# Projections of an attention and FFN layer: key and value chunks in turn, the first x tile ahead of the weights, weight and token sums split around the last totals

### What does this kernel compute?

```python
def _layernorm(x, axis=-1, eps=1e-5):
    m = jnp.mean(x, axis=axis, keepdims=True)
    v = jnp.var(x, axis=axis, keepdims=True)
    return (x - m) / jnp.sqrt(v + eps)

# attention: 16 heads of 128, ring over 4 shards = plain softmax attention over all 4096 tokens
q = hidden_states @ wq.T + bq
k = hidden_states @ wk.T + bk
v = hidden_states @ wv.T + bv
attn = softmax(q k^T / sqrt(128)) v
attn @ wo.T + bo

# ffn: W1, W3 are 8192x2048, W2 is 2048x8192; fwht is the normalised Walsh-Hadamard transform
hidden = fwht(silu(x @ W1.T) * (x @ W3.T))
out = hidden @ W2.T

# layer, x is (2, 4096, 2048) float32
x = x + _layernorm(attn_ref(_layernorm(x)))
x = x + _layernorm(ffn_ref(_layernorm(x)))
```

### Which lines change?

The order of the chunks becomes key, value, key, value in groups 0 to 2, and in the last group the chunk of queries and keys comes first and the four value chunks after it. The first value weights are asked for only when the first x tile has landed, and come in two halves with a semaphore each, so that the direct values are computed by halves of 256 columns. Two of the three small constant loads move behind six x tiles. Norms and transposes of the next group are made two at a time in key chunks only, and x tiles are loaded two ahead at key chunks. The four sums of weights are split in two before and two after the last total of the chunk before, and the sums of token quarters for the next group are put around the last totals of the last unit of a group. The first `VB` buffer of the attention is loaded one chunk before the projections end. The functions called are in the diff.

```diff
--- before.py
+++ after.py
@@ -26,8 +26,8 @@
 
 
 
-CHUNKS = ([(n, kind, i) for n in range(3) for kind in "kv" for i in range(4) if (n, kind, i) != (0, "v", 0)]
-          + [(3, "v", i) for i in range(4)] + [(3, "qk", 0)])
+CHUNKS = ([(n, kind, i) for n in range(3) for i in range(4) for kind in "kv" if (n, kind, i) != (0, "v", 0)]
+          + [(3, "qk", 0)] + [(3, "v", i) for i in range(4)])
 NC = len(CHUNKS)
 DUOS = [(c, i) for c, (n, kind, x) in enumerate(CHUNKS) for i in range(2 if kind == "v" else 1)]
 ND = len(DUOS)
@@ -242,6 +242,7 @@
         return stack.enter_context(nc.semaphore(name))
 
     with stack:
+        s_id = sem("s_id")
         s_const = sem("s_const")
         s_memset = sem("s_memset")
         s_x = [sem(f"s_x{i}") for i in range(6)]
@@ -252,7 +253,7 @@
         s_std = sem("s_std")
         s_dve = sem("s_dve")
         s_xn = sem("s_xn")
-        s_rawv = sem("s_rawv")
+        s_rawv = [sem(f"s_rawv{i}") for i in range(2)]
         s_vp = sem("s_vp")
         s_vpe = sem("s_vpe")
         s_stv = sem("s_stv")
@@ -266,7 +267,7 @@
         s_st = [sem(f"s_st{i}") for i in range(2)]
         s_km = [sem(f"s_km{i}") for i in range(2)]
         s_vb = [sem(f"s_vb{i}") for i in range(2)]
-        s_rq = sem("s_rq")
+        s_rq = [sem(f"s_rq{i}") for i in range(2)]
         s_rk = sem("s_rk")
         s_bS = sem("s_bS")
         s_pj = sem("s_pj")
@@ -355,6 +356,11 @@
             n, kind, i = CHUNKS[c]
             return (n == 0 and kind == "k") or (n == 1 and kind == "v")
 
+        def left(e, kind, i):
+
+            c = CHUNKS.index((0 if kind == "k" else 1, kind, i))
+            e.wait_ge(s_ws[c % 2], ws_total[c])
+
         def raw_free(e, c):
             if c >= 2:
                 chunk_done(e, c - 2)
@@ -363,7 +369,7 @@
 
         def store_done(e, c):
 
-            e.wait_ge(s_st[c % 2], 16 * (c // 2 + 1))
+            e.wait_ge(s_st[c % 2], 16 * sum(1 for z in range(c + 1) if z % 2 == c % 2 and CHUNKS[z][1] != "qk"))
 
         def up_weights(e, f):
             if f == 0:
@@ -378,7 +384,9 @@
 
             @block.gpsimd
             def _(e):
-                e.dma_start(out=raw[1][:, :], in_=wvb[0]).then_inc(s_rawv, 16)
+                e.wait_ge(s_x[0], 16)
+                for f in range(2):
+                    e.dma_start(out=raw[1][:, f * 4096:(f + 1) * 4096], in_=wvb[0, :, f * 4096:(f + 1) * 4096]).then_inc(s_rawv[f], 16)
                 for c, (n, kind, i) in enumerate(CHUNKS):
                     if c == 0:
                         e.wait_ge(s_x[5], 16)
@@ -396,13 +404,13 @@
                             e.dma_start(out=raw[c % 2][:, :], in_=wvb[i]).then_inc(s_raw[c % 2], 16)
                     if c == POS[3]:
                         chunk_done(e, POS[3] - 1)
-                        e.dma_start(out=qraw[0][:, :], in_=wqb[1]).then_inc(s_rq, 16)
+                        e.dma_start(out=qraw[0][:, :], in_=wqb[1]).then_inc(s_rq[0], 16)
                 for b in range(2, NB, 2):
                     if b == 2:
                         chunk_done(e, NC - 1)
                     else:
                         e.wait_ge(s_pj, 7 * (b - 1))
-                    e.dma_start(out=qraw[1][:, :], in_=wqb[b // 2 + 1]).then_inc(s_rq, 16)
+                    e.dma_start(out=qraw[1][:, :], in_=wqb[b // 2 + 1]).then_inc(s_rq[b // 2 % 2], 16)
                     if b < 10:
 
                         for z in range(4):
@@ -441,9 +449,7 @@
 
             @block.sync
             def _(e):
-                e.dma_start(out=sb_ident[:, :], in_=consts[:, 0:128]).then_inc(s_const, 16)
-                e.dma_start(out=sb_h128[:, :], in_=consts[:, 128:256]).then_inc(s_const, 16)
-                e.dma_start(out=sb_bcol[:, :], in_=bcols).then_inc(s_const, 16)
+                e.dma_start(out=sb_ident[:, :], in_=consts[:, 0:128]).then_inc(s_id, 16)
 
                 def load_x(m):
                     if m >= 6:
@@ -452,12 +458,13 @@
                     e.dma_start(out=xf[xbuf[m]][:, :], in_=x_all[r:r + 128, :]).then_inc(s_x[xbuf[m]], 16)
 
                 for m in range(10):
+                    if m == 6:
+                        e.dma_start(out=sb_h128[:, :], in_=consts[:, 128:256]).then_inc(s_const, 16)
+                        e.dma_start(out=sb_bcol[:, :], in_=bcols).then_inc(s_const, 16)
                     load_x(m)
                 e.wait_ge(s_vpe, 8)
                 e.dma_start(out=vd[0:4, :, 0:SP].rearrange("h p k -> p h k"),
                             in_=stg[1].ap().rearrange("p (h k) -> p h k", h=4)).then_inc(s_stv, 16)
-
-                norms = {1: [0], 2: [1], 3: [2], 4: [3, 4], 5: [5, 6], 6: [7]}
                 for c, (n, kind, i) in enumerate(CHUNKS):
                     if keeps(c):
                         raw_ready(e, c)
@@ -466,10 +473,9 @@
                                         in_=raw[c % 2].ap().rearrange("p (b n) -> p b n", b=2)).then_inc(s_ws[c % 2], 16)
                         else:
                             e.dma_start(out=wv_bf[i], in_=raw[c % 2][:, :]).then_inc(s_ws[c % 2], 16)
-                    if n < 3:
-                        for z in norms.get(c - POS[n] + 1, []):
-                            m = 8 * (n + 1) + z
-                            if m >= 10:
+                    if n < 3 and kind == "k":
+                        for m in (8 * (n + 1) + 2 * i + 2, 8 * (n + 1) + 2 * i + 3):
+                            if m < 32:
                                 load_x(m)
                     if kind != "qk":
                         e.wait_ge(s_ev, EV * (LAST[c] + 1))
@@ -484,6 +490,7 @@
                     if z < NC and not cast_load(z):
                         raw_free(e, z)
                         zn, zkind, zi = CHUNKS[z]
+                        left(e, "v" if zkind == "v" else "k", zi)
                         if zkind == "k":
                             e.dma_start(out=raw[z % 2].ap().rearrange("p (b n) -> p b n", b=2),
                                         in_=wk_bf[2 * zi:2 * zi + 2].rearrange("b p n -> p b n")).then_inc(s_rawp[z % 2], 16)
@@ -496,12 +503,14 @@
                         store_done(e, POS[3] - 2)
                         for h in range(2):
                             e.dma_start(out=km[h][:, :], in_=kd[h]).then_inc(s_km[h], 16)
-
-                store_done(e, NC - 3)
-                store_done(e, NC - 2)
-                e.wait_ge(s_stv, 16)
-                for h in range(2):
-                    e.dma_start(out=VB[h][:, :], in_=vd[h]).then_inc(s_vb[h], 16)
+                    if c == NC - 2:
+                        store_done(e, NC - 4)
+                        store_done(e, NC - 2)
+                        e.wait_ge(s_stv, 16)
+                        e.dma_start(out=VB[0][:, :], in_=vd[0]).then_inc(s_vb[0], 16)
+
+                store_done(e, NC - 1)
+                e.dma_start(out=VB[1][:, :], in_=vd[1]).then_inc(s_vb[1], 16)
 
                 def load_k(b):
                     if b == 1:
@@ -597,25 +606,39 @@
                     e.wait_ge(s_xn, m + 1)
                     transposes(m, xn[m % 2], s_tp, s_tev)
 
-                e.wait_ge(s_const, 16 * 3)
-
-                def plain_values(m):
-                    e.wait_ge(s_tev, 4 * (m + 1))
-                    if m >= 4:
-                        e.wait_ge(s_vpe, m - 3)
-                    w = raw[1].ap().rearrange("p (f j n) -> p j f n", f=2, j=16)
-                    for j in range(16):
-                        last = e.matmul(bank(m % 4).rearrange("p (f n) -> p f n", f=2),
-                                        XB[0][:, j * SP + m * 128:j * SP + (m + 1) * 128], w[:, j], start=(j == 0), stop=(j == 15))
-                    last.then_inc(s_vp, 1)
-
-                for m in range(8):
+                e.wait_ge(s_id, 16)
+
+                def plain_values(m, halves):
+
+                    if halves[0] == 0:
+                        e.wait_ge(s_tev, 4 * (m + 1))
+                        if m >= 4:
+                            e.wait_ge(s_vpe, m - 3)
+                    w = raw[1].ap().rearrange("p (f j n) -> p f j n", f=2, j=16)
+                    for f in halves:
+                        e.wait_ge(s_rawv[f], 16)
+                        for j in range(16):
+                            last = e.matmul(bank(m % 4)[:, f * 256:(f + 1) * 256], XB[0][:, j * SP + m * 128:j * SP + (m + 1) * 128],
+                                            w[:, f, j], start=(j == 0), stop=(j == 15))
+                    if halves[-1] == 1:
+                        last.then_inc(s_vp, 1)
+
+                x_transposes(0)
+                for m in range(1, 5):
                     x_transposes(m)
-                    if m == 1:
-                        e.wait_ge(s_rawv, 16)
-                    if m >= 1:
-                        plain_values(m - 1)
-                plain_values(7)
+                    plain_values(m - 1, (0,))
+                plain_values(0, (1,))
+                plain_values(1, (1,))
+                x_transposes(5)
```

(134 more changed lines are left out.)

### Where does the old version spend its time?

How to read it: one execution, slowest core, us unless ns; L and a number is a source line. 1 busy time by engine, 2 the same in 40 slices (tenths; PEclk the granted TensorE clock), 3 DMA queues, 4 the chain that set the end, 5 groups by cost and what they waited for, 6 DMA issues and landing times.

```text
span 2915.8 us, 45487 instructions; the slowest of 8 cores (2897.9 to 2915.8 us)
## 1 busy us (share of the span) xinstructions
PE 2750.3 (94%) x14722; PEld 1423.9 (49%) x14944; DVE 1681.8 (58%) x2448; ACT 1092.1 (37%) x1653; POOL 59.0 (2%) x113
## 2 busy tenths in 40 slices
PE   4989999998999999999999899999999997999996
PEld 2457486487844444444334444444444443444442
DVE  5556565554346666666667656675766765433343
ACT  3223232232268888888843333333322330000002
POOL 0000000000000000000000000000000000000000
PEclk9999999999999999999999999999999998999998
DMA  8885595554433545322454644554644647645456
GB/s 203 198 212 155 163 233 198 178 169 120 135 105 87 113 110 103 93 84 73 134 152 145 117 82 84 102 123 87 140 93 87 155 85 164 151 86 112 84 150 227
DMA packets 73506, 385.83 MB, mean 132 GB/s; under 512 B 9152, under 2 KB 9152, under 8 KB 48064
## 3 DMA queue, kind: packets, MB, share of 16 engines
q0 software_dynamic: 16208, 160.44, 30.8%
q1 hardware_dynamic: 57072, 222.47, 22.7%
HBM read 443.64 MB, written 90.24 MB: 183 GB/s over the span
## 4 chain that ended last, share of the span: by engine, by line
PE 82%; DVE 6%; DMA 4%; issue 4%; ACT 2%; DVEq 0%; ACTq 0%; SPq 0%; POOL 0%; POOLq 0%
PE ps L830 26%; PE ps L634 21%; PE ps L905 12%; PE ps L698 6%; PE ps L768 6%; PE ps L737 5%; PE ps L792 4%; ACT P L1029 2%; DMA hre<-hd 2%; PE ps L592 1%; DVE R L1326 1%; DMA raw<-wkb 1%; PE ps L840 1%; PE ps L608 1%; DMA xf<-x_all 1%
## 5 line engine op out<-in xcount | busy, mean ns | idle before, releaser
L1029 ACT ACTIVATE P<-ps 128x1024 bf16<-128x1024 f32 x512 | 520.1, 1026 | 107.4 <-PE ps L698 66.5
L830 PE MATMUL ps<-YB,uraw 128*128 128x512 bf16 x1458 | 329.2, 379 | 1.6
L768 PE MATMUL ps<-P,VB 128*128 128x512 bf16 x994 | 298.6, 379 | 16.2 <-DVE Oun L1300 13.1
L988 ACT COPY sc<-ps 128x256 f32<-128x256 f32 (+1 forms) x258 | 112.8, 437 | 512.2 <-PE ps L634 499.9
L1090 ACT COPY us<-ps 128x512 f32<-128x512 f32 x192 | 112.5, 587 | 446.9 <-PE ps L830 446.9
L1326 DVE TENSOR_TENSOR R<-P,P 128x1024 bf16<-128x1024 bf16 x256 | 176.7, 691 | 174.3 <-ACT P L1029 167.3
L1464 DVE TENSOR_TENSOR us<-ps,us 128x512 f32<-128x512 f32 x192 | 131.1, 690 | 210.9 <-ACT us L1090 113.0
L830 PE MATMUL ps<-YT,uS 128*128 128x512 bf16 x1004 | 232.2, 382 | 4.2 <-DVE YT L1384 3.0
L830 PEld LDWEIGHTS ps<-YB,uraw 128*128 128x128 bf16 x1488 | 145.6, 98 | 175.6
L698 PE MATMUL ps<-QT,km 128*128 128x512 bf16 x753 | 225.8, 380 | 5.5 <-ACT P L1029 2.7
L905 PE MATMUL ps<-comb,hre 128*128 128x512 bf16 x881 | 211.2, 385 | 18.9 <-DMA hre<-hd 15.1
(11 more groups left out here) (165 smaller groups left out, 3951.3 us busy)
## 6 DMA issues: line engine op xcount, KB each, us to landing
uraw<-w POOLq DMA_DIRECT2D x31, 2048.0 KB, 15.3
draw<-w2b POOLq DMA_DIRECT2D x16, 2048.0 KB, 15.7
xf<-x_all SPq DMA_DIRECT2D x28, 1024.0 KB, 13.0
raw<-wvb POOLq DMA_DIRECT2D x8, 2048.0 KB, 19.0
vd<-stg SPq DMA_DIRECT2D x16, 1024.0 KB, 5.6
raw<-wk_bf SPq DMA_DIRECT2D x8, 2048.0 KB, 12.2
raw<-wv_bf SPq DMA_DIRECT2D x8, 2048.0 KB, 12.3
VB<-vd SPq DMA_DIRECT2D x16, 1024.0 KB, 8.7
```

The costliest lines, as they stand in the source:

```text
L768: last = e.matmul(bank(4 + hh), VB[h % 2][:, t * 128:(t + 1) * 128], P[m % 4][:, hh * 512:(hh + 1) * 512], start=(t == 0), stop=(t == TAU ...
L830: last = e.matmul(bank(b), left, token_part(p, YB, YT, kj, 0, 512), start=(p in ("P1", "P2", "P7") and kj == 0), stop=(kj == 7), skip_grou ...
L988: e.copy(sc[which][j][:, 0:width], bank(b)[:, 0:width]).then_inc(s_cp, 1)
L1029: e.activation(P[m % 4][:, :], ps[m % 2][:, :], AF.Exp, bias=EXP_SHIFT, scale=EXP_SCALE).then_inc(s_exp, 1)
```

### How fast was the old version?

| | |
|---|---|
| time, median of 3 | 2912.22 us (2910.81 to 2970.42) |
| profiled execution, its own time | 2917.37 us |
| span of its slowest core | 2915.8 us |
| TensorE busy | 2750.3 us (94%) |
| VectorE busy | 1681.8 us (58%) |
| ScalarE busy | 1092.1 us (37%) |
| granted TensorE clock, mean of each core | 0.987 to 0.989 |
| first matmul | at 31.92 us |
| TensorE busy in 140 to 180 us | 32.62 us, granted clock 0.87 |
| TensorE busy in 660 to 700 us | 32.93 us, granted clock 1.00 |

### What was predicted before the run?

TensorE was taken to bound the stage up to the end of the projections, so only its idle time could be won: 8 + 15 + 4 - 3 = 24 us off 2912.2, so 2888 us; range 2871 to 2905 us.

### What happened to the run time?

Faster: a run takes 0.65% less time than it did.

The changed kernel takes 0.9935 of the time before, 95% interval 0.9915 to 0.9955: on 2912.2 us that is 18.9 us less (13 to 25), which is 2893 us. The median over all six executions, 3255.66 us, lies far above the range of the forecast (2871 to 2905 us) but is no measure of the change: in four of them the cores of one die had a granted clock of 0.81 to 0.89, and the ratio rests on the other two, of 2892.1 and 2892.5 us. The forecast was 2888 us, 24 us less.

A forecast was written before the change was run, and what follows sets the result against it.

The forecast's parts named there:

- the term for the key weights: Key-weight loads after first-quarter value chunks shrink, as those chunks ask for no x tiles and store no weights: 4 of 7.2 us.
- the start: First x tile, with value weights held behind it, lands at 9 to 12 us, not 22.17 us: 8 us counted of some 12.
- the main term: VectorE's value-chunk totals: two weight sums moved behind the last total, long key chunk after each value chunk; 15 of 17.9 us back.
- Costs: Key chunks with two norms, token sums at three group ends, and x tiles possibly delaying weights: 3 us taken off.

### Why the prediction came out as it did

**Outcome.** The forecast was 24 us less, 2888 us, within 2%. Measured were 18.9 us less (13 to 25) or 2893 us. The direction held and the size was off by 5 us, but not every term did: the term for the key weights failed, the start was credited to a cause that was not needed and sized too high, and the main term was credited to the wrong part of the change.

**Main cause: VectorE's totals.** The forecast said that TensorE waits 17.9 us on the totals of value chunks because four weight sums of 1.22 us each stand ahead of the last total, and that 15 us of it would come back. This was the main cause of the gain: in the changed kernel no such wait is left within the projections, whose end moves from 819.0 to 791.7 us on the median core: the 17.9 us are the largest part of the 27.3 us. With only the split of the four sums put into the kernel before, 1.2 to 2.2 us of some 18 us were left on the four cores read, the stage ended 15.1 us earlier, and the whole kernel took 0.9955 (0.9931 to 0.9979) of its time. But the forecast gave the 15 us to the split together with the order, and did not see that they are alternatives. With the split taken back out of the changed kernel, the stage ended only 1.6 us later. A value chunk is there followed by a key chunk in all groups but the last; the key chunk's first pair of products takes 3.5 us, and hides most of the late total. That it is the order that hides it, and not the norms that moved out of the value chunks with it, is argued and has no run of its own.

**Weights: this step failed.** The forecast counted 4 us for a load of key weights of 28 us that did not fit into 24.5 us of products, since the new order leaves fewer transfers beside it. The load did shrink, to 19.8 us, but the wait went only from 4.3 to 4.0 us on the mean of the eight cores: 0.3 us in place of 4. The 7.2 us that the forecast started from were one core's; the others had 1.3 to 8.2 us, and on four cores the wait grew. What the step missed is when the load may start. Its buffer must first be stored to DRAM in bf16. That store took 21.6 to 25.4 us before, and the load was asked for 1.9 to 6.1 us after the buffer's last product. In the changed kernel SyncE issued the store at 98 to 100 us, only after it had waited for the first chunk's results; it took 29.4 to 34.1 us beside the next weights and two x tiles, and the load was asked for 6.4 to 10.1 us after the last product. With that store issued at 92 to 96 us, TensorE waited 0 to 0.4 us for these weights, and the stage ended 5.0 us earlier than the changed kernel's.

**Start: the size too high, the reason not the one that was needed.** The forecast said that the first x tile takes 22 us because it shares the transfer engines with the value weights, so that holding the weights would bring it at 9 to 12 us; it counted 8 us. (It called the 36.6 us on normalised tiles a wait for the first one; they are seven waits, of which the first is 31.9 us.) The tile did land at 9 us. But it landed at 8.8 us too when the weights were not held, and at 8.5 to 10.2 us in the kernel before when only two small constant loads (32 and 24 KB) were moved from in front of the x tiles to behind them. Moving these constants was enough; they were held up beside the casting load: in the kernel before, in the first 12 us of core 4, SyncE's queue moved 0.08 MB beside 1.08 MB of the casting queue, and the load of 24 KB landed 19.0 us after its issue. Whether the hold alone, with the constants left in front, would have been enough too was not run.

```profile
q0 software_dynamic: 66, 1.08, 69.5%
q1 hardware_dynamic: 338, 0.08, 3.2%
...
sb_bcol<-bcols SPq DMA_DIRECT2D x1, 24.0 KB, 19.0
```

These lines are packets, MB and the share of the 16 engines' time, and then the load with its us to landing. The Trainium skill, "DMA: Bandwidth & Descriptors", section "Queues, rings and completion order", says that each engine alternates between its queue rows packet by packet. If the profile's packets are the ones meant there, a packet of some 240 bytes (0.08 MB in 338) takes a turn beside a casting packet of 16 KB on average (1.08 MB in 66 packets); the trace agrees in direction, and no run here counts the turns.

The hold has another use: it brings the second tile, which VectorE takes before it scales the first one, by 11.7 us in place of 18.6 us. With the old order of transfers put back into the changed kernel the stage ended 5.5 us later: the term was put at 8 and measured 5.5 us. Against the kernel before, 4.5 us of the earlier start reach the first chunk. The rest went because the tiles behind the first come hardly earlier: the fourth is taken up 2.0 us earlier on core 4 where the first comes 14.7 us earlier, with the transfer engines busy throughout (a DMA share of 0.96 before and 0.98 after from 2 to 34 us on core 4). The forecast's own argument, that tiles and weights together need the same transfer time, held.

TensorE's clock fell in this stretch, but it did not decide. It was granted in full on core 4 from 40 to 60 us before:

```profile
40.00:60.00 20.00, 18.80 (x131) 9.96 (x130) 16.10 (x26) 10.26 (x23) 1.27 (x1) 1.00 0.87 170
```

and not after:

```profile
40.00:60.00 20.00, 19.97 (x196) 17.50 (x194) 11.31 (x20) 9.95 (x23) 0.00 (x0) 0.91 0.88 182
```

With the old order of transfers put back, TensorE began only at 30 us and the clock was 0.91 on six of eight cores all the same, so that the early start is not what cost it; the direct values by halves of 256 columns, in bursts that wait for tiles, are common to these kernels and absent before, but no run changes them alone. And in the kernel with all four weight sums ahead of the last total, whose start is that of the changed kernel, one core had 1.00 throughout; TensorE waited there for tiles instead, and its first chunk began at 70.58 us, beside 70.2 to 71.8 us on the other seven.

**Costs: taken off where nothing was lost.** Two norms per key chunk nearly fit, as forecast: from 75 to 800 us TensorE waited for normalised tiles 3.0 us in all on the worst core, 2.3 us on the next and 1.5 us or less on the others. The token sums hold the first total of the next chunk by 2.2 us at three group ends, where the forecast said 3 us and about what they cost before. Before, such waits took 8.6 us on core 0 (4.0 on token sums, 4.6 on key totals), after 6.6 us: 2 us were won where 3 were taken off.

**Luck in the sum.** The start and the key weights were put 6 to 7 us too high, the totals (17.9 us gone in place of 15) and the costs 8 us too low. The sum came near the stage's gain of 27.3 us because these errors nearly cancel.

**From the stage to the whole time.** The stage ends 27.3 us earlier, the slowest core's span is 24.9 us shorter (2915.8 to 2890.9 us), and the timed executions are 18.9 us shorter. The profiled execution of the kernel before took 2917.4 us, while three of its timed ones took 2910.1 to 2912.2 us, so the pair of profiles shows 5 to 7 us more than the times do. And four cores of the changed kernel's profile needed 2093.2 to 2098.0 us from the end of the stage to their last instruction, where all cores of the kernel before needed 2085.9 to 2092.8 us; their granted clock over the span was 0.984 to 0.987, against 0.987 to 0.989 on all cores before. Four further kernels with the changed kernel's code from there on (with the weight sums, the hold, the early store or the old order of transfers varied) needed 2083.3 to 2093.2 us on every core, so that this code is not what slows them. What gave these cores the lower clock stays open.

### What carries over to other kernels?

Before a gain is credited to one edit of several, ask whether another of them hides the same wait: here the split of the sums and the rest of the change each removed most of 17.9 us, and together hardly more. Read a wait on a transfer from several cores before it enters a sum, and look at what releases the buffer (here a store queued behind an unrelated wait), not only at how long the load takes. Small loads of constants that nobody needs early belong behind the first large tiles of their queue, and what starts the pipeline may be the second tile, if the program takes it before it finishes the first. An earlier first tile is worth only what the later tiles gain, where the transfer engines are busy throughout.

### What did the runs show of the hardware that was not expected?

- A load of 24 KB in rows of 192 bytes took 19.0 us to land while a casting load of 2 MB ran on the other queue. With it and another small load in front, the first x tile was there at 22.6 to 24.7 us; with both behind, at 8.5 to 10.2 us.
- A plain bf16 store of 2 MB took 29.4 us beside a casting load and two x tiles, longer than the casting load of the same chunk size after it (19.8 us). In the kernel before such a store took 21.6 to 25.4 us.
- The granted clock from 40 to 60 us was 1.00 on all eight cores before and 0.86 to 0.95 after, where TensorE worked in short bursts of products of 256 columns and transposes. It was 0.91 on six of eight cores, too, when TensorE began only at 30 us. The one core that kept 1.00 in a kernel with the same start reached the first chunk no earlier (70.58 us).
